# Apply stage of a quantised self attention on eight cores: value products by four heads, and another order of its other work

## The edit

Value products are issued for four heads at a time, every second step, instead of for two heads in every step; the order of head places changes with it (the four heads of a group take the four places of 32 rows), the rounded exponentials get four buffers instead of three, and VectorE places the values in four instructions instead of two. The transposes of the next norm move from step 8 to step 0 a batch later; cross queries move from steps 5 and 7 to 6 and 8, the first query turn from 6 to 5. The turned outputs oT lie in the space of weights no longer used. Products of the identity are added: eight and three before the first steps, in steps of batch 0, and four instead of two in the steps that already had them (WARM_LATENT, both attentions).

```diff
--- before.py
+++ after.py
@@ -973,7 +973,7 @@
 def head_rows_at(h):
 
 
-    return 2 * (h // 4) + h % 2, h // 2 % 2
+    return PER_TILE * (h // (2 * PER_TILE)) + h % PER_TILE, h // PER_TILE % 2
 
 
 class Banks:
@@ -1280,7 +1280,8 @@
 E_UNITS = 8
 WARM_CROSS = 5
 WARM_FOUND, WARM_SHARED, WARM_FIRST_TURNS, WARM_FILL, WARM_DRAIN = 3, 5, 4, 3, 2
-WARM_REDUCED, WARM_MISSING, WARM_LATENT = 7, 3, 2
+WARM_REDUCED, WARM_MISSING, WARM_LATENT = 7, 3, 4
+WARM_SHIFTS, WARM_TURN, WARM_TURNED_NORM, WARM_LIGHT = 8, 3, 5, 3
 FILL_STEPS = (5, 10)
 
 
@@ -1815,7 +1816,7 @@
     with P:
         S, wo = G.scalars, G.qw[name + "_wo"]
         banks = Banks(P, 6)
-        BUFFERS = 3
+        BUFFERS, INT_BUFFERS, GROUPS = 3, 4, PAIRS // 2
         unit = lambda n: G.psum[:, (n % 2) * 1024:(n % 2 + 1) * 1024].rearrange("p (a n) -> p a n", a=2)
 
         o_tile = lambda c: G.psum[:, 2048 + c % 2 * 512 + c // 2 * N:2048 + c % 2 * 512 + (c // 2 + 1) * N]
@@ -1823,20 +1824,19 @@
         v_scaled = P.sb("v_scaled", [128, KT * C])
         V = P.sb("V", [128, 2, KT, HEADS * SLOT], BF16)
         E = P.sb("E", [128, BUFFERS, 2, KT * N])
-        E_int = P.sb("E_int", [128, BUFFERS, 2, KT * N], BF16)
-        oT = P.sb("oT", [128, 3, N])
+        E_int = P.sb("E_int", [128, INT_BUFFERS, 2, KT * N], BF16)
+        oT = G.qw["l0s_wqkv"][:, 0, 0:3 * N].rearrange("p (c n) -> p c n", n=N)
         logs = P.sb("logs", [128, batches * HALVES * HEADS])
         O_TILES = 3
         last_pair_of = [3, 7, 9]
-        o_rows = [128, 128, 64]
 
 
         CHUNKS = [(0, 1), (2, 3), (4,)]
-        USES = {1: [("q", 1)], 2: [("out", 0)], 3: [("q", 2)], 4: [("out", 1)], 5: [("Q", 0)], 6: [("q", 0)],
-                7: [("Q", 1)], 8: [("xT", 0), ("xT", 1)]}
+        USES = {0: [("xT", 0), ("xT", 1)], 1: [("q", 1)], 2: [("out", 0)], 3: [("q", 2)], 4: [("out", 1)],
+                5: [("q", 0)], 6: [("Q", 0)], 8: [("Q", 1)]}
         if not own_kv:
-            USES = {1: USES[1], 2: USES[2], 3: USES[3], 4: USES[4]}
-        LAG = {("q", 0): -1, ("q", 1): 0, ("q", 2): 0, ("Q", 0): 2, ("Q", 1): 2}
+            USES = {1: [("q", 1)], 2: [("out", 0)], 3: [("q", 2)], 4: [("out", 1)]}
+        LAG = {("q", 0): -1, ("q", 1): 0, ("q", 2): 0, ("Q", 0): 2, ("Q", 1): 2, ("xT", 0): 2, ("xT", 1): 2}
         batch_of = lambda i, kind, c: i - LAG.get((kind, c), 1)
         use, m, contexts_at = {(0, "q", 0): 0}, 1, {}
         for i in range(batches + 2):
@@ -1860,8 +1860,8 @@
         shifts_ready = P.event("shifts_ready", 1)
         v_scaled_ready = P.event("v_scaled_ready", 1)
         v_ready = P.event("v_ready", 1)
-        scores_ready, exp_ready, rounded, pv_done = (P.event(n, PAIRS) for n in
-                                                     ("scores_ready", "exp_ready", "rounded", "pv_done"))
+        scores_ready, exp_ready, rounded = (P.event(n, PAIRS) for n in ("scores_ready", "exp_ready", "rounded"))
+        pv_done = P.event("pv_done", GROUPS)
         o_copied = P.event("o_copied", O_TILES)
         x_ready = P.event("x_ready", HALVES)
         reduced = P.event("reduced", 1)
@@ -1936,6 +1936,9 @@
                     m = use[i, kind, c]
                     issued[0] = m + 1
                     banks.wait_free(pe, m)
+                    if (i, kind, c) == (0, "xT", 0):
+                        for _ in range(WARM_TURNED_NORM):
+                            nc.tensor.matmul(banks[m][:, 0:128], G.ident[:, :], G.ident[:, :], start=True, stop=True)
                     if kind == "q":
                         if (i, c) == (1, 0):
                             pe.wait_ge(rest_shifts_ready, 1)
@@ -1978,46 +1981,49 @@
                                                         q_turned[:, i % 2, j, :], start=True, stop=True)
                     last.then_inc(scores_ready.sem, 1)
 
-                def weights_times_v(n):
-                    i, p = divmod(n, PAIRS)
-                    if p == 0:
+                def weights_times_v(m):
+                    i, g = divmod(m, GROUPS)
+                    if g == 0:
                         pe.wait_ge(*v_ready.at(i, 1))
-                    if own_kv and n == 0:
+                    if own_kv and m == 0:
                         pe.wait_ge(context_read, START_LATE)
-                    slots = [head_rows_at(2 * p + a) for a in range(2)]
-                    tile = slots[0][0] // PER_TILE
-
-                    if i >= 1 and p == 0:
+
+                    if i >= 1 and g == 0:
                         pe.wait_ge(*o_copied.at(i - 1, 3))
-                    if i >= 1 and p == 4:
+                    if i >= 1 and g == 2:
                         pe.wait_ge(*o_copied.at(i - 1, 2))
-                    if p == 8:
+                    if g == 4:
                         pe.wait_ge(*o_copied.at(i, 1))
-                    pe.wait_ge(rounded.sem, n + 1)
+                    pe.wait_ge(rounded.sem, 2 * m + 2)
                     for k, kk in enumerate(key_tiles):
-                        for a in range(2):
-                            row, second = slots[a][0] % PER_TILE * SLOT, slots[a][1]
-                            h = 2 * p + a
-                            last = nc.tensor.matmul(o_tile(tile)[row:row + SLOT, :],
+                        for c in range(PER_TILE):
+                            h = g * PER_TILE + c
+                            slot, second = head_rows_at(h)
+                            row = slot % PER_TILE * SLOT
+                            last = nc.tensor.matmul(o_tile(slot // PER_TILE)[row:row + SLOT, :],
                                                     V[0:kk, i % 2, k, h * SLOT:(h + 1) * SLOT],
-                                                    E_int[0:kk, n % BUFFERS, a, k * N:(k + 1) * N],
+                                                    E_int[0:kk, (2 * m + c // 2) % INT_BUFFERS, c % 2,
+                                                          k * N:(k + 1) * N],
                                                     start=k == 0 and not second,
-                                                    stop=k == KT - 1 and bool(second),
+                                                    stop=k == KT - 1 and (second == 1 or g == GROUPS - 1),
                                                     skip_group_check=True)
                     last.then_inc(pv_done.sem, 1)
 
                 if own_kv:
                     for n in range(START_LATE):
                         context(n, G.psum[:, 2048 + n * 512:2560 + n * 512]).then_inc(context_ready, 1)
+                    P.warm_bank(pe, 0, WARM_SHIFTS)
                 else:
                     P.warm_bank(pe, 0, WARM_SHARED)
                 pe.wait_ge(*shifts_ready.at(0, 1))
                 bank_use(0, "q", 0)
+                if own_kv:
+                    P.warm_bank(pe, 0, WARM_TURN)
                 for n in range(batches * PAIRS):
                     i, p = divmod(n, PAIRS)
                     scores(i, p)
-                    if n >= 2:
-                        weights_times_v(n - 2)
+                    if n >= 3 and n % 2:
+                        weights_times_v(n // 2 - 1)
                     for kind, c in USES.get(p, []):
                         if i == 0 and p in contexts_at:
                             m = use["context", contexts_at[p]]
@@ -2028,8 +2034,9 @@
                             bank_use(batch_of(i, kind, c), kind, c)
                     if p not in USES and i == 0:
                         warm(WARM_LATENT)
-                for n in (batches * PAIRS - 2, batches * PAIRS - 1):
-                    weights_times_v(n)
+                    elif own_kv and i < 1 and (p not in USES or USES[p][0][0] == "q"):
+                        warm(WARM_LIGHT)
+                weights_times_v(batches * GROUPS - 1)
                 for i in (batches, batches + 1):
                     for p in sorted(USES):
                         for kind, c in USES[p]:
@@ -2103,16 +2110,17 @@
                     v.wait_ge(*v_scaled_ready.at(i, 1))
                     kp = key_tiles[0]
 
-                    for s in range(2):
-                        out = V[0:kp, i % 2, :, :].rearrange("p t (m s a r) -> p (t m) s a r", s=2, a=2, r=SLOT)
-                        src = v_scaled[0:kp, :].rearrange("p (m s a d) -> p m s a d", s=2, a=2, d=DH)
-                        last = nc.vector.tensor_scalar(out[:, :, s, :, s * DH:(s + 1) * DH], src[:, :, s], MAGIC, None,
-                                                       ALU.subtract)
+                    for t in range(KT):
+                        for s in range(2):
+                            out = V[0:kp, i % 2, t, :].rearrange("p (g a r) -> p g a r", a=PER_TILE, r=SLOT)
+                            src = v_scaled[0:kp, t * C:(t + 1) * C].rearrange("p (g a d) -> p g a d", a=PER_TILE, d=DH)
+                            last = nc.vector.tensor_scalar(out[:, s::2, :, s * DH:(s + 1) * DH], src[:, s::2],
+                                                           MAGIC, None, ALU.subtract)
```

(22 more changed lines are left out.)

## The program it belongs to

```python
B, N, C, H, M, CC = (8, 256, 320, 20, 77, 192)

def fq_sym(x, bits=8):
    qmax = 2.0 ** (bits - 1) - 1.0
    delta = jnp.maximum(jnp.max(jnp.abs(x)), 1e-08) / qmax
    return jnp.clip(jnp.round(x / delta), -qmax - 1.0, qmax) * delta

def fq_zero(x, bits=8):
    levels = 2.0 ** bits - 1.0
    delta = jnp.maximum(jnp.max(x), 1e-08) / levels
    return jnp.clip(jnp.round(x / delta), 0.0, levels) * delta

def attention(x, ctx, Wq, Wk, Wv, Wo, bo, heads):
    q, k, v = fq_sym(x @ Wq), fq_sym(ctx @ Wk), fq_sym(ctx @ Wv)   # split into 20 heads of 16
    w = fq_zero(softmax(einsum('bhnd,bhmd->bhnm', q, k) * dh ** (-0.5)))
    out = einsum('bhnm,bhmd->bhnd', w, v)
    return out @ Wo + bo

x = x + attention(layer_norm(x, ln1_g, ln1_b), layer_norm(x, ln1_g, ln1_b), Wq1, Wk1, Wv1, Wo1, bo1, heads)
x = x + attention(layer_norm(x, ln2_g, ln2_b), ctx, Wq2, Wk2, Wv2, Wo2, bo2, heads)
x = x + geglu_ff(layer_norm(x, ln3_g, ln3_b), Wff1, bff1, Wff2, bff2)
...
```

## Baseline

| | |
|---|---|
| time, median of 3 runs | 868.25 us (866.77 to 898.17) |
| the profiled execution's own time | 871.28 us |
| its span, slowest core (core 1); all cores | 869.4 us; 859.2 to 869.4 us |
| busy, TensorE / VectorE / ScalarE / GpSimd | 91% / 54% / 46% / 23% |
| granted clock, core 1; median of each die | 0.937; 0.946 and 0.946 |
| self attention's apply on core 1 | steps from about 262 to 414 us, drain to about 429 us |
| exponentials of that stage (L2083) | 80, of 1107/1114/1136 ns |
| cross attention's apply on core 1 | 10 exponentials from 531.2 to 540.1 us |

### Profiler output for the unedited kernel

How to read it: one execution, slowest core, us unless ns; L and a number is a source line. 1 busy time by engine, 2 the same in 40 slices (tenths; PEclk the granted TensorE clock), 3 DMA queues, 4 the chain that set the end, 5 groups by cost and what they waited for, 6 DMA issues and landing times. The chain is left out here.

```text
span 869.4 us, 15283 instructions; the slowest of 8 cores (859.2 to 869.4 us)
## 1 busy us (share of the span) xinstructions
PE 787.3 (91%) x5734; PEld 457.7 (53%) x5734; DVE 466.8 (54%) x860; ACT 396.3 (46%) x660; POOL 201.6 (23%) x397
## 2 busy tenths in 40 slices
PE   7998989999989998999889998899989899999875
PEld 5555643333343444444545556667566567656663
DVE  5667488888724578878577744314533311224521
ACT  1211348888875667677047785111433121120540
POOL 1004157567313000010087621002010002001000
PEclk9999999999995779999989999999999998758997
DMA  6500000000000000000000070403025314100000
GB/s 187 145 1 1 0 2 2 2 2 3 2 1 1 2 1 1 1 2 2 1 15 16 18 271 1 145 0 111 2 69 197 108 37 113 58 1 1 1 1 15
DMA packets 15366, 33.36 MB, mean 38 GB/s; under 512 B 7744, under 2 KB 11360, under 8 KB 14784
## 3 DMA queue, kind: packets, MB, share of 16 engines
q1 hardware_dynamic: 14720, 30.91, 11.9%
q10 hardware_dynamic: 576, 1.48, 0.6%
HBM read 30.98 MB, written 0.33 MB: 36 GB/s over the span
## 5 line engine op out<-in xcount | busy, mean ns | idle before, releaser
L1769 DVE TENSOR_REDUCE max_all<-units 128x4 f32<-128x1024 f32 (+1 forms) x120 | 144.1, 1202 | 35.8 <-PE units L1591 20.4
L1739 ACT ACTIVATE l0s_statistics_E<-units,scalars 128x512 f32<-128x512 f32 x160 | 105.2, 690 | 20.4 <-PE units L1614 19.3
L2083 ACT ACTIVATE l0s_apply_E<-units,scalars 128x1024 f32<-128x1024 f32 x80 | 87.8, 1115 | 30.3 <-PE units L1973 29.8
L2171 DVE TENSOR_SCALAR l0s_apply_E_int<-l0s_apply_E 128x1024 bf16<-128x1024 f32 x80 | 57.6, 721 | 38.1 <-ACT l0s_apply_E L2083 38.1
L1614 PE MATMUL units<-l0s_statistics_shifted,arena 32*128 32x256 bf16 x320 | 59.5, 271 | 9.0 <-ACT l0s_statistics_E L1739 8.9
L1200 PE MATMUL units<-l0s_wqkv_sb,project_turned 128*128 128x320 f32 x192 | 58.8, 449 | 1.5 <-DVE project_turned L1032 1.4
L1739 ACT ACTIVATE l0c_statistics_E<-units,scalars 120x512 f32<-120x512 f32 x80 | 51.9, 687 | 15.8 <-PE units L1611 15.2
L1627 PE MATMUL units<-l0s_statistics_E,l0s_statistics_ones 128*32 128x256 f32 x640 | 50.9, 391 | 0.7 <-ACT l0s_statistics_E L1739 0.4
L1200 PEld LDWEIGHTS units<-l0s_wqkv_sb,project_turned 128*128 128x128 f32 x192 | 35.3, 194 | 20.9 <-issue 7.8
L2001 PE MATMUL units<-l0s_apply_E_int,l0s_apply_V 128*32 128x256 bf16 x320 | 34.9, 302 | 7.0 <-DVE l0s_apply_oT L2115 3.5
L295 POOL TENSOR_TENSOR l0s_apply_rstd<-l0s_apply_var,mhalf 128x2 f32<-128x2 f32 x8 | 7.4, 920 | 140.1 <-DVE l0s_apply_var L272 140.1
(11 more groups left out here) (435 smaller groups left out, 1505.9 us busy)
## 6 DMA issues: line engine op xcount, KB each, us to landing
arena<-in_l0f_w SPq DMA_DIRECT2D x1, 3840.0 KB, 15.2
weights<-in_l1f_w SPq DMA_DIRECT2D x1, 3840.0 KB, 15.4
x_sb<-in_x SPq DMA_DIRECT2D x1, 1600.0 KB, 12.5
arena<-in_l0f_w SPq DMA_DIRECT2D x1, 1600.0 KB, 18.4
weights<-in_l1f_w SPq DMA_DIRECT2D x1, 1600.0 KB, 18.6
l0s_wqkv_sb<-in_l0s_wqkv ACTq DMA_DIRECT2D x3, 480.0 KB, 8.2
ctx_blocks<-l0c_statistics_k_rows SPq DMA_DIRECT2D x28, 37.5 KB, 2.0
x_sb<-in_x SPq DMA_DIRECT2D x3, 320.0 KB, 4.3
```

The lines of the kernel that those rows point to most:

```text
L1739: nc.scalar.activation(E[0:key_parts, m % E_UNITS, 0:cols], exp_bank(m)[0:key_parts, 0:cols], ACT.Exp, scale=S[0:key_parts, SCORE:SCORE + ...
L1769: nc.vector.tensor_reduce(G.max_all[:, i * HALVES:(i + 1) * HALVES, AT_ONCE * p:AT_ONCE * (p + 1)] .rearrange("p t h -> p h t"), scores_of ...
L2083: nc.scalar.activation(E[0:kk, n % BUFFERS], unit(n)[0:kk, :, 0:KT * N], ACT.Exp, scale=S[0:kk, SCORE:SCORE + 1]).then_inc(exp_ready.sem, 1)
L2171: nc.vector.tensor_scalar(E_int[0:kk, n % BUFFERS].rearrange("p a n -> p (a n)"), E[0:kk, n % BUFFERS].rearrange("p a n -> p (a n)"), MAGI ...
```

## Forecast, written ahead of the run

The clock was taken to set the pace of the stage's first batches, TensorE's own work that of the later ones. Sum: 868 - 10 - 2 - 8 + 1 = 849 us, range 840 to 863.

## Timing with the edit

The kernel now needs 1.0% more time.

| | before | changed |
|---|---|---|
| time, median | 867.64 us (4 runs) | 877.57 us (4 runs, 874.83 to 878.65) |
| ratio to the kernel before | | 1.0103, 95% interval 1.007 to 1.0135 |
| the profiled execution: its time, its cores | 871.28 us; 859.2 to 869.4 us | 874.83 us; 858.0 to 873.0 us |
| mean granted clock of its slowest core | 0.937 | 0.937 |

The change makes the kernel 1.0% slower. In some executions the cores of a die run at a lower clock and the time is some per cent longer; the ratios leave these out, so a ratio need not be the quotient of the two medians. The profile shown is that of core 5, the slowest.

What follows compares the result with a forecast made beforehand.

Steps and rivals of the forecast that it cites:

- Added products hold the clock at the start: First batches, at half clock before: added products fill TensorE's standing, 10 to 13 us off at six chances in ten, counted 8.
- Eight value products on four column groups: Value products of the steps: eight take 0.35 to 0.45 us instead of 0.66, as part of the time scales with the clock.
- That time would shorten the batches: Value products: 0.2 to 0.3 us saved forty times shortens the stage by 8 to 12 us, counted as 10.
- The other order evens out the waits: Waits for copies of outputs: heavy work on even steps, value products on odd ones evens out gaps, 2 us off.
- strongest way to the other side: Column groups not side by side, VectorE's waits on whole groups stalling steps, or batch 0 longer at half clock: 871 us.
- The clock stays full once it is full: Later batches: full clock from 320 to 400 us, read from the profile before; no term allows for a later fall.
- two cases, clock held or not held in the first batches: First batches: about 845 us for the kernel with the clock held, 857 us without; held given six chances in ten.
- The drain: Behind the last step: the norm turned a batch later moves transposes there, cross stage gets more added products; 1 us back.

## Afterwards

### Why the prediction was wrong

The forecast was 849 us with a range of 840 to 863 us; the kernel took 877.57 us, 1.0% more than before. The main cause: the value products by four heads and the new order both give TensorE more standing at the turn of a batch, where its last steps meet the first of the next, and in most batches the clock falls to half behind it. With twelve products of identity matrices put into that standing, whose results nobody reads, and nothing else but the wait for the bank that they write, all cores keep a clock of 1.00 from 300 to 400 us where the changed kernel has 0.83 to 0.90, the steps of the stage take 138.7 us instead of 149.6 us, and the kernel takes 867.66 us, 0.9972 of the kernel before instead of 1.0103.

**Added products hold the clock at the start (10 to 13 us, if they do): right, but worth little at the end.** Ahead of the first steps TensorE stood for 1.99 and 0.69 us, and now for 0.21 us. The clock stays at 1.00 from 268 to 280 us on every core, where it was 0.50, and the changed kernel begins batch 2 nearly 12 us earlier than the kernel before (first exponential at 294.6 us instead of 306.2 us, mean of the cores). With the rest of the change but without the added products the clock is 0.50 there again, and batch 2 begins some 9 us later than with them (303.6 us instead of 294.5 us, cores 0 to 3), so about 9 us of the lead are theirs. At the end of the kernel only some 2 us of it were left: without them it takes 881.66 us, a ratio of 1.0127 instead of 1.0103. A slip of the sum besides: six chances in ten of 10 to 13 us are 6 to 8 us, and it took 8.

**Eight value products on four column groups take 0.35 to 0.45 us: right, and better.** They take 0.33 us from issue to issue, the time of four before, so five groups in a batch free about 1.6 us of TensorE. The Trainium skill has the same effect on its page "TensorE: Matmul & The Clock Gate", section "Measured speedup vs the span model": three tiles side by side by columns ran 2.38 times as fast as one after another. The trace agrees in kind: four column groups give 2.0 times the rate of two.

**That time would shorten the batches (8 to 12 us): this step failed.** It took a shorter TensorE to be a shorter batch. At the turn of a batch the steps hold little but scores, and ScalarE needs 1.11 us for each exponential, so time taken from TensorE there becomes standing. At full clock TensorE is busy 14.56 us in a batch of the changed kernel, where it had been 16.01 us, but the batch takes 17.5 us instead of 17.3 us: the freed time is all given back in waits (0.39, 1.68 and 0.71 us at the turn, where it had been 0.33, 0.30 and 0.70 us). With value products by four heads as the only change to the kernel before, TensorE waits 0.65 us for the exponential and 0.71 us for its rounding, against the same 0.33, 0.30 and then 0.70 us in a longer and busier turn before; the clock falls, the steps take 157.0 us instead of 148.6 us, and the kernel takes 875.14 us, a ratio of 1.0124.

**The other order evens out the waits (2 us): this step failed too.** It made the longest wait of all. The query turn of step 1 takes the bank in which the transposes of the next norm lie, and VectorE, busy without a gap from 355 to 360 us, reads them only after the roundings and the copies of outputs that stand ahead in its order. TensorE stands 1.68 us for it, and 0.71 us again at the next bank. The forecast counted work per step and did not follow who frees a bank. It named in-order waits of VectorE in its strongest way to the other side, but on whole groups of value products, and not on this bank. In the kernel before, with this order as the only change, the wait is 1.43 us, a batch at full clock takes 18.1 us, one with a fall 19.7 us, and the kernel takes 885.63 us, a ratio of 1.0188. With the old order put back into the changed kernel it takes 875.08 us, a ratio of 1.0051 instead of 1.0103.

**The clock stays full once it is full: the assumption behind the sum, and the largest single part of the miss.** The forecast had two cases, clock held or not held in the first batches, and took the full clock after 320 us for granted. In the kernel before it was 0.98 to 1.00 from 320 to 400 us, with TensorE busy 73.3 of 80 us. On the slowest core of the changed kernel five of the six batches from batch 2 on have a fall and take 19.4, 19.6, 21.6, 18.8 and 22.7 us, with output products at up to 3.57 us instead of 1.88 us for six; the one without a fall takes 17.5 us. From the first exponential of batch 2 to the last of the stage the cores need 118.2 us on average instead of 105.1 us, so the lead of nearly 12 us is lost and a little more. With the standing filled by products it is 107.3 us. The Trainium skill describes such a loop on the page "TensorE: Matmul & The Clock Gate", section "HAM oscillation — how this bites in real kernels": a wait for transfers of about 3 to 5 us, which comes back in every pass, lets the clock drop in every pass. The trace agrees only in part: the waits are for VectorE and far shorter, 1.68 and 0.71 us, and behind such waits the clock fell in most passes but not in all.

**The drain (1 us back): too small.** From the last exponential to the first one of the cross statistics it is 38.7 us instead of 36.2 us, as a mean of the cores. The drain, the work left over behind the last step, has six more transposes, and the slowest core has a clock of 0.69 from 415 to 420 us, where it had been 1.00; what each of the two costs was not measured apart.

The falls after 300 us are not the price of a clock held early: the kernel without any added products has its first batches at half clock as before and still has clocks of 0.83 to 0.91 in 320 to 400 us on cores 0 to 3, and the order alone in the kernel before, without added products either, has its falls too.

What stays open: why the clock falls behind these waits in one batch and not in the next. The parts do not add up (1.24% and 1.88% alone, 1.27% together without the added products), and no run shows why. And the slowest core loses more than the mean of the cores: in four runs of the changed kernel they stand at 875.1 and 866.1 us, in 24 runs of the kernel before on two chips at 866.2 and 859.8 us. In the profiled executions the steps of the stage take 145.4 to 155.5 us on the cores of the changed kernel, before 147.3 to 149.8 us, as each core has its own falls. The last 300 us of the program, which the change does not touch, take 296.4 to 307.7 us on the cores of the changed kernel and 300.6 to 310.4 us before. What decides this for a core was not tried.

### What to carry to other kernels

Before time is taken off TensorE, look at the stretch where it waits for another engine already: work removed there becomes standing, and a standing that returns in every pass can halve the clock for the heavy products behind it. In this kernel that cost more than the work was worth. When a use of a rotating buffer is moved, follow who frees the buffer, in that engine's own order of instructions, up to the next user. And a forecast on the clock should ask at every later stretch whether it still holds there, not only where the change wants to raise it.

### What the runs showed of the hardware

- Eight products of 128x256 on four column groups take 0.33 us from issue to issue, the same as four on two column groups.
- Behind waits of only 0.65 and 0.71 us at the turn of a batch the next value products already ran at half clock (0.62 us instead of 0.40 us); in the kernel before the clock stayed at 1.00 behind 0.33, 0.30 and 0.70 us.
- Products of the identity as fill held the clock: 1.00 on all cores from 300 to 400 us, where it was 0.83 to 0.90. One product of two 128x128 f32 tiles is two records and about 0.24 us, so twelve are 2.9 us.
- Waits at the turn of a batch do not always make the clock fall: with 1.68 and 0.71 us it stayed at 1.00 in the batch from 356 to 374 us, and with 1.68 and 0.62 us it fell to 0.50 in the one before.
- Cores of one execution that run the same program differed by 21.8 us (841.9 and 863.7 us), at mean clocks of 0.982 and 0.953.
